# Heads turned inside the value projection, eight light rows made during the attention, casts issued earlier

**Trace summary.** How to read it: one execution, slowest core, us unless ns; L and a number is a source line. 1 busy time by engine, 2 the same in 40 slices (tenths; PEclk the granted TensorE clock), 3 DMA queues, 4 the chain that set the end, 5 groups by cost and what they waited for, 6 DMA issues and landing times.

```text
span 938.6 us, 15200 instructions; the slowest of 8 cores (934.0 to 938.6 us)
## 1 busy us (share of the span) xinstructions
PE 751.0 (80%) x4600; PEld 375.9 (40%) x4674; DVE 508.1 (54%) x1361; ACT 417.6 (44%) x800; POOL 89.4 (10%) x142
## 2 busy tenths in 40 slices
PE   0744688989999999996147686779979999999995
PEld 0722344545555555553023232234334444444442
DVE  3346757777787787787677888887330020100010
ACT  1212246767787875555465545467113400133000
POOL 6111000010000000002111111111202000100001
PEclk9998889999999999999578989899979999999998
DMA  8999992279999991006102365546694002300113
GB/s 171 171 207 207 231 173 71 88 180 113 113 114 113 112 113 26 2 2 105 42 34 81 126 198 191 191 139 227 216 277 163 1 2 44 45 2 1 20 25 45
DMA packets 32977, 102.78 MB, mean 110 GB/s; under 512 B 5377, under 2 KB 6657, under 8 KB 32386
## 3 DMA queue, kind: packets, MB, share of 16 engines
q0 software_dynamic: 17728, 58.99, 40.0%
q1 hardware_dynamic: 14978, 42.80, 12.9%
q10 hardware_dynamic: 192, 0.02, 0.0%
HBM read 108.34 MB, written 46.14 MB: 165 GB/s over the span
## 4 chain that ended last, share of the span: by engine, by line
PE 59%; DVE 14%; issue 13%; ACT 5%; DMA 5%; POOL 1%; DVEq 1%; another core or an unknown queue 1%; ACTq 0%; POOLq 0%
PE pX L1388 6%; PE pCR L1388 6%; PE pVA L1214 6%; PE pX L1256 6%; PE pVB L1216 6%; PE pCR L1256 6%; DMA WVb<-WV 5%; PE pCB L1404 3%; PE pVB L1404 3%; PE pVA L1403 3%; PE pCA L1403 3%; ACT ob L505 3%; DVE p1s L659 1%; PE pT L1186 1%; DVE h2x L1017 1%
## 5 line engine op out<-in xcount | busy, mean ns | idle before, releaser
L1216 PE MATMUL pVB<-WVb,hT 128*128 128x512 bf16 x256 | 99.4, 388 | 0.5 <-issue 0.3
L1214 PE MATMUL pVA<-WVb,hT 128*128 128x512 bf16 x252 | 98.5, 391 | 0.4 <-DVE big L1001 0.3
L1256 PE MATMUL pX<-OWb,ob 128*128 128x512 bf16 x256 | 62.0, 386 | 14.7 <-DVE OWb L898 14.1
L1388 PE MATMUL pX<-OWb,x 128*128 128x512 bf16 x251 | 61.7, 386 | 2.0 <-DVE OWb L1141 1.6
L1151 DVE TENSOR_TENSOR h<-pVA,Rb 128x512 f32<-128x512 f32 x4 | 2.8, 692 | 109.0 <-PE pVB L1406 109.0
L1388 PE MATMUL pCR<-OWb,x 128*128 128x512 bf16 x249 | 60.9, 384 | 0.4
L1256 PE MATMUL pCR<-OWb,ob 128*128 128x512 bf16 x256 | 60.5, 379 | 0.0
L647 ACT ACTIVATE WVb<-pX,hcol 128x512 bf16<-128x512 f32 x16 | 11.0, 687 | 98.1 <-PE pX L1388 98.1
L505 ACT ACTIVATE ob<-pX,bvF 128x128 bf16<-128x128 f32 x128 | 36.5, 368 | 37.3 <-PE pX L1242 37.3
L1256 PEld LDWEIGHTS pX<-OWb,ob 128*128 128x128 bf16 x256 | 25.1, 99 | 45.9 <-issue 16.8
L956 DVE SCALAR_TENSOR_TENSOR big<-x,nm,Rb 128x1024 bf16<-128x1024 f32 x32 | 40.9, 1277 | 0.6 <-DVE nm L938 0.4
(11 more groups left out here) (335 smaller groups left out, 1795.9 us busy)
## 6 DMA issues: line engine op xcount, KB each, us to landing
x<-x_in SPq DMA_DIRECT2D x32, 512.0 KB, 12.4
d_hw<-hw POOLq DMA_DIRECT2D x8, 2048.0 KB, 89.2
y<-x SPq DMA_DIRECT2D x32, 512.0 KB, 5.0
x<-d_hw POOLq DMA_DIRECT2D x8, 2048.0 KB, 14.2
x<-wmod POOLq DMA_DIRECT2D x24, 512.0 KB, 52.4
d_h<-ob SPq DMA_DIRECT2D x16, 256.0 KB, 2.3
WVb<-WV POOLq DMA_DIRECT2D x4, 512.0 KB, 40.1
OWb<-OW POOLq DMA_DIRECT2D x4, 512.0 KB, 71.1
```

What stands on the lines that cost most here:

```text
L1214: e.matmul(T["pVA"], T["hT"][:, j * 128:(j + 1) * 128], T["WVb"][:, j * 1024: j * 1024 + 512], start=(j == 0), stop=(j == 7))
L1216: m = e.matmul(T["pVB"], T["hT"][:, j * 128:(j + 1) * 128], T["WVb"][:, j * 1024 + 512: (j + 1) * 1024], start=(j == 0), stop=(j == 7))
L1256: m = e.matmul(T[bank], T["outT"][:, j * 128:(j + 1) * 128], T["OWb"][:, j * 1024 + half * 512: j * 1024 + half * 512 + 512], start=(j == ...
L1388: m = e.matmul(T["w1ps"][b % 2], T["v_hw1b"][:, at: at + 128], T["hTg"][j][:, s * 512:(s + 1) * 512], start=(s == 0), stop=(s == 7))
```

**Starting point.**

| | us |
|---|---|
| median of 3 runs | 945.97 (945.32 to 947.58) |
| the profiled execution's own time | 940.45 |
| its span on the slowest core | 938.6 |
| PE / DVE / ACT / POOL busy | 751.0 / 508.1 / 417.6 / 89.4 |
| PE, DVE, ACT busy in 440 to 460 us | 2.0, 12.4, 10.7 |
| PE, DVE, ACT busy in 500 to 540 us | 27.5, 34.6, 20.5 |

**Task.**

```python
h = _layernorm(x) * (1 + ca) + sa                     # x is 4096 x 1024 for each core
cross, diag, extra = exp(clip(h@k1 + p1)), exp(clip(h@k2)), exp(clip(h@k3))
values = h @ value_weight                              # 16 heads of 64
num = cumsum(cross * values) * p2e * extra + values * diag
den = cumsum(cross) * p2e * extra + diag
x = x + ga * ((num / den) @ output_weight)
h = _layernorm(x) * (1 + cb) + sb
light = gelu(rms_norm(h) @ light_w1 + b1) @ light_w2 + b2           # all tokens, hidden 512
scores = coor_descent(h @ routing_token, k=1152, n_iters=50)        # then the top 1024 tokens
heavy = gelu(rms_norm(h[top]) @ heavy_w1 + b1) @ heavy_w2 + b2      # hidden 4096
x = x + gb * (light + heavy at the chosen tokens)
```

**Change tried.** In the attention heads_turn(c-1) moves from behind V into V, and the output projection's two halves stand before and behind the sums (cumulate). Rows 0 to 7 of the light part are made in iterations 23 to 31 of the attention in one tile h2 and one bf16 row outbf, stored to d_h, and loaded again for the light part. The light weights are cast to bf16 in DRAM and loaded from there after V. The casts wait for 24 chunks of x and not for 32. The routing takes 36 pops ahead of the light loop and 2 at each of its places instead of 3. Junk outputs and semaphores are moved to suit.

```diff
+NPRE = 8
+PRE_AT = 23
...
-    T["hl"] = (T["outbf"], T["hbf"], T["hT"], T["outT"])
+    T["hl"] = (T["hbf"], T["hT"], T["outT"], T["outbf"])
...
 sp_program:
+    for n in range(NPRE):
+        spill(n)
+    for n in range(4):
+        reload(n)
     e.wait_ge(S["s1"], NCH)
     e.wait_ge(S["sq2"], NCH)
...
+    for n in range(4, NPRE):
+        reload(n)
...
 pool_program:
     for k in range(NXS):
-        e.wait_ge(S["x", k], 16 * (NCH // NXS))
+        e.wait_ge(S["x", k], 16 * (NCH // NXS - 1))
+    e.dma_start(T["d_lw1"], T["lw1"]).then_inc(S["cast1"], 16)
+    e.dma_start(T["d_lw2"], T["lw2"]).then_inc(S["cast1"], 16)
...
+    for n in range(NPRE):
+        inv_norm(n)
+    e.wait_ge(S["vals"], NCH)
+    e.wait_ge(S["cast1"], 96)
+    (v_lw1b and v_lw2b loaded from d_lw1 and d_lw2)
...
 act_program, iteration c:
         if c >= 3:
             second_var(c - 3)
         if c == 20:
             second_rstd(0)
+        if PRE_AT < c <= PRE_AT + NPRE:
+            norm_sq(c - PRE_AT - 1)
...
         if c > 0:
             heads_out(c - 1)
         if c + 1 < NCH:
             turned(c + 1)
...
+        if PRE_AT < c <= PRE_AT + NPRE:
+            norm_scale(c - PRE_AT - 1)
...
-PRE_POPS = 2
-SLOT_POPS = 3
+PRE_POPS = 36
+SLOT_POPS = 2
...
 dve_program:
     def second_scale(n):
-        h = T["h2t"][n % 2]
-        if n == 1:
+        h = T["h2t"][n % 2] if n >= NPRE else T["h2"]
+        if n == 0:
+            e.wait_ge(S["sbr"], 1)
+        if n == NPRE + 1:
             e.wait_ge(S["gb_ev"], 1)
-        if n >= 2:
+        if 1 <= n <= NPRE:
+            e.wait_ge(S["hh"], n)
+        if n > NPRE:
             e.wait_ge(S["hh"], n - 1)
...
         gates(c)
         if c >= 2:
             residual_b(c - 2)
+        if PRE_AT <= c < PRE_AT + NPRE:
+            second_scale(c - PRE_AT)
         shares_open(c)
...
         past_part(c)
...
         if c in RSTD_AT:
             first_shift(RSTD_AT[c])
+        if PRE_AT <= c < PRE_AT + NPRE:
+            second_shift(c - PRE_AT)
...
 pe_program, iteration c:
-        val_proj(c, 4, 8)
+        val_proj(c, 4, 6)
+        if c > 1:
+            heads_turn(c - 1)
+        val_proj(c, 6, 8)
...
-        if c > 0:
-            heads_turn(c - 1)
+            heads_turn(0)
         if c + 1 < NCH:
             turn(c + 1)
-        cumulate(c)
...
         if c > 0:
-            out_project(c - 1)
+            out_project(c - 1, 0)
+        cumulate(c)
+        if c > 0:
+            out_project(c - 1, 1)
...
     def light_transpose(c):
-        e.wait_ge(S["hh"], c + 1)
+        if c < NPRE:
+            e.wait_ge(S[f"rl{c % 4}"], 16 * (c // 4 + 1))
+        else:
+            e.wait_ge(S["hh"], c + 1)
```

More of the change, by code:

```diff
@@ L120, in _declare @@
     d("d_h", [N, D], BF16, kind="Internal")
+    d("d_lw1", [D, DL], BF16, kind="Internal")
+    d("d_lw2", [DL, D], BF16, kind="Internal")
     d("d_hw1", [D, DH], BF16, kind="Internal")
@@ L293, in sp_program, with spill, reload @@
     e.dma_start(T["hcol"], T["lghgF"]).then_inc(S["lg"], 16)
+    def spill(n):
+        e.wait_ge(S["hh"], n + 1)
+        e.dma_start(T["d_h"][n * 128:(n + 1) * 128, :], T["hl"][n % 4] if n >= NPRE else T["outbf"]).then_inc(S[f"sp{n % 4}"], 16)
+    def reload(n):
+        if n < 4:
+            done, count = (("hn_tp", NCH), ("vals", NCH), ("o_b", NCH), (f"sp{(NPRE - 1) % 4}", 16 * ((NPRE - 1) // 4 + 1)))[n]
+            e.wait_ge(S[done], count)
+        else:
+            e.wait_ge(S["l_tp"], n - 3)
+        e.wait_ge(S[f"sp{n % 4}"], 16 * (n // 4 + 1))
+        e.dma_start(T["hl"][n % 4], T["d_h"][n * 128:(n + 1) * 128, :]).then_inc(S[f"rl{n % 4}"], 16)
+    for n in range(NPRE):
+        spill(n)
+    for n in range(4):
+        reload(n)
     e.wait_ge(S["s1"], NCH)
@@ L296, in sp_program @@
     e.dma_start(T["lb2f"], T["lb2"]).then_inc(S["lb2"], 16)
-    e.dma_start(T["lists"], T["c_lists"]).then_inc(S["iota"], 16)
+    e.dma_start(T["lists"], T["c_lists"]).then_inc(S["jsh"], 16)
     e.dma_start(T["jsh"], T["c_jsh"]).then_inc(S["jsh"], 16)
[L300 to L305, removed]
+    for n in range(4, NPRE):
+        reload(n)
     for c in range(NCH):
-        if c + 8 < NCH:
+        if NPRE <= c + 8 < NCH:
             spill(c + 8)
@@ L341, in pool_program @@
         e.dma_start(T["OWb"][:, k * 2048:(k + 1) * 2048].rearrange("p (s o) -> p s o", s=2),
-                    T["OW"][k * 256:(k + 1) * 256, :].rearrange("(s p) o -> p s o", p=128)).then_inc(S[f"ow{k}"], 16)
+                    T["OW"][k * 256:(k + 1) * 256, :].rearrange("(s p) o -> p s o", p=128)).then_inc(S[f"ow{k // 2}"], 16)
     e.wait_ge(S["modf_mm"], 1)
@@ L353, in pool_program @@
         e.dma_start(T["d_hw2"][p * 1024:(p + 1) * 1024, :], T["hw2"][p * 1024:(p + 1) * 1024, :]).then_inc(S["cast2"], 16)
[L355 to L359, removed]
     def inv_norm(n):
@@ L368, in inv_norm @@
         e.tensor_tensor(T["knc"][:, j:j + 1], T["n2g"][:, j:j + 1], T["kcol"][:, 3:4], ALU.pow).then_inc(S["kn"], 1)
-    inv_norm(0)
+    for n in range(NPRE):
+        inv_norm(n)
+    e.wait_ge(S["vals"], NCH)
+    e.wait_ge(S["cast1"], 96)
+    e.dma_start(T["v_lw1b"].rearrange("p (s o) -> p s o", s=8),
+                T["d_lw1"].rearrange("(s p) o -> p s o", p=128)).then_inc(S["lw1"], 16)
+    e.dma_start(T["v_lw2b"].rearrange("p (s o) -> p s o", s=4),
+                T["d_lw2"].rearrange("(s p) o -> p s o", p=128)).then_inc(S["lw2"], 16)
     e.wait_ge(S["car"], NCH - 1)
@@ L374, in pool_program @@
     e.dma_start(T["usqb"], T["c_usq"][:, 128:256]).then_inc(S["usq"], 16)
-    for n in range(1, 9):
-        inv_norm(n)
-    for n in range(9, NCH):
+    for n in range(NPRE, NCH):
         inv_norm(n)
@@ L383, in pool_program @@
                     e.wait_ge(S[f"y{k}"], 16 * (p + 1))
-                e.wait_ge(S["cast1"], 64)
+                e.wait_ge(S["cast1"], 96)
                 e.dma_start(T["v_hw1b"][:, p * 8192:(p + 1) * 8192].rearrange("p (s o) -> p s o", s=8),
@@ L484, in second_var @@
             e.wait_ge(S["sq2"], c)
-        if c >= NCH - 2:
-            e.wait_ge(S["hn_tp"], NCH)
-        e.activation(T["jkA"] if c < NCH - 2 else T["hbf"], xrow(T, c), AF.Square, bias=T["nm"][:, c:c + 1],
+        if c == PRE_AT - 2:
+            e.wait_ge(S["ln_sq"], NCH - NBN)
+        e.activation(T["jkA"] if c < PRE_AT - 2 else T["jkB"], xrow(T, c), AF.Square, bias=T["nm"][:, c:c + 1],
                      accum_out=T["vc"][:, c:c + 1]).then_inc(S["sq2"], 1)
@@ L513, in norm_sq @@
         if n == 0:
-            e.wait_ge(S["sq2"], NCH - 2)
-        if n == 1:
[L516 to L522, removed]
+            e.wait_ge(S["sq2"], PRE_AT - 2)
+        if 1 <= n < NPRE:
+            e.wait_ge(S[f"sp{(n - 1) % 4}"], 16 * ((n - 1) // 4 + 1))
+        if n >= NPRE:
             e.wait_ge(S[f"sp{n % 4}"], 16 * (n // 4))
             e.wait_ge(S["l_tp"], n - 3)
-        e.activation(T["hl"][n % 4], T["h2t"][j], AF.Square, scale=1.0 / 32.0,
+        tile = T["h2t"][j] if n >= NPRE else T["h2"]
+        row = T["hl"][n % 4] if n >= NPRE else T["outbf"]
+        e.activation(row, tile, AF.Square, scale=1.0 / 32.0,
                      accum_out=T["n2c"][:, j:j + 1]).then_inc(S["n2"], 1)
@@ L531, in norm_scale @@
         e.wait_ge(S["n2"], n + 1)
-        e.activation(T["hl"][n % 4], T["h2t"][j], AF.Identity,
+        tile = T["h2t"][j] if n >= NPRE else T["h2"]
+        row = T["hl"][n % 4] if n >= NPRE else T["outbf"]
+        e.activation(row, tile, AF.Identity,
                      scale=T["knc"][:, j:j + 1]).then_inc(S["hh"], 1)
@@ L574, in act_program @@
     second_var(NCH - 2)
-    norm_sq(0)
     second_var(NCH - 1)
     second_rstd(1)
-    norm_scale(0)
     e.wait_ge(S["s1"], NCH)
@@ L581, in act_program @@
     e.activation(T["GBb2"], T["h2x"], AF.Copy, scale=2.0).then_inc(S["gb_ev"], 1)
-    norm_sq(1)
     e.wait_ge(S["es_in"], 1)
@@ L585, in act_program @@
     e.wait_ge(S["es"], 1)
-    e.wait_ge(S["s1"], NCH)
     for q in range(4):
@@ L607, in act_program @@
     e.wait_ge(S["lg"], 16)
[L608 to L619, removed]
+    for c in range(4):
+        stage_h(c)
     light_gelu(0, 0)
     light_gelu(0, 1)
-    norm_sq(6)
-    norm_scale(5)
     stage_h(4)
     light_gelu(0, 2)
-    norm_sq(7)
-    norm_scale(6)
     stage_h(5)
@@ L630, in act_program @@
     norm_sq(8)
-    norm_scale(7)
     stage_h(6)
@@ L674, in routing_dve @@
     e.tensor_scalar(T["vv"], T["es"], T["pTOT"][:, 0:1], None, ALU.min).then_inc(S["rt_own"], own.up())
-    e.wait_ge(S["jsh"], 16)
+    e.wait_ge(S["jsh"], 32)
     for r in range(NDIG):
@@ L717, in routing_dve @@
     e.tensor_copy(T["slot_i32"], T["tF"]).then_inc(S["rt_own"], own.up())
-    e.wait_ge(S["iota"], 16)
     e.wait_ge(S["rt_own"], own.n)
@@ L781 @@
     RSTD_AT[4 * (_g - 1)] = _g
-PRE_POPS = 2
-SLOT_POPS = 3
-PRE_PLACES = 3 * 2 + 4 * 3
-DIG_SLOT = -(-(3 * NITER - PRE_POPS * PRE_PLACES) // (4 * SLOT_POPS))
+PRE_POPS = 36
+SLOT_POPS = 2
```

(34 more changed lines are left out.)

**Forecast.** TensorE was taken to pace the attention, VectorE close behind; under the new order VectorE's loop, then the h2 wait, set the chunk. Sum: 946 - 3 + 58 - 34 - 1 = 966 us, between 950 and 984, slower 0.88.

**After the run.** The edit cost 6.5% of the run time.

The changed kernel takes 1007.57 us (median of 4 runs, the fastest 1004.47) against 945.64 us for the kernel before in the same comparison: a ratio of 1.0649, 95% interval 1.0605 to 1.0694, or 62 us slower. One of the four runs, 1059.13 us, had the cores of one die at a lower granted clock, and the ratio leaves it out. The profiled execution took 1004.47 us, its span on the slowest core 1002.9 us.

The account below looks back on a forecast made before the run.

Parts of the forecast that it names:

- Earlier casts feed nothing on this path: Casts to DRAM issued earlier: claimed to feed nothing on the path that sets the time, so no entry in the sum.
- VectorE may not overwrite h2 until ScalarE has scaled the previous row, 18.2 us a chunk, 57 us: Attention chunks 24 to 30: shares wait for tile h2, 8.1 us more a chunk, 57 us, plus 1 us for chunk 23.
- The new order leaves a period of about 9.95 us and saves 3 us: Attention, TensorE's order: VectorE's loop sets the period, about 9.95 us against 10.1, saving 3 us over 23 chunks.
- the slack of 0.6 us: VectorE's attention loop: 0.6 us taken off the 10.1 us chunk, with the 0.42 wait, before adding 0.85.
- the 0.85 us of head matmuls: TensorE in the attention: head matmuls put between the key sums and the end of V, adding 0.85 us to VectorE's loop.
- 34 us come back before the light loop: Between attention and first light addition: rows ready, addition at about 465 without the eight chunks against 498.6, 34 us less.
- The light loop gives perhaps 1 us more: Light loop behind the first addition: same VectorE work, perhaps 1 us less.
- The strongest way to the other side: Early-row chunks: ScalarE scales early, h2 wait short, each chunk costs only the 1.3 us shift, near 919 us; faster 0.08.

**Why the prediction was right in direction and wrong in size.**

Forecast was 966 us (950 to 984) and slower; measured were 1007.57 us. The main cause of the measured outcome is waits added inside the attention, three of them, and each was taken out alone or put in alone: casts issued too early (29 us came back when they waited for all of x again), a wait for the tile h2 placed ahead of the chunk's shares (25 us came back by moving that instruction to the end of the chunk), and TensorE's new order, the heads turned inside V and the sums between the output halves (8 us when put into the kernel before alone). 29, 25 and 8 make the 62 us; the intervals of the first two are about 5 us wide to each side, so that they meet it exactly is luck. With all three put right the kernel took 942.9 us against 940.9, ratio 1.0009: what the early rows still cost in the attention comes back behind it.

- **Earlier casts feed nothing on this path.** This step of the prediction failed, and it is most of the miss. The prediction counted only what waits for the casts, not what shares the DMA engines with them. Seven loads of x that are issued after the casts landed 152.2 us after their issue, 7.7 before the change. ScalarE, which sums a row of x nine chunks ahead, waited 25.4 us for row 28 and 8.9 for row 29, and the whole kernel with it. With the casts put back alone the kernel took 974.2 us, a ratio of 1.0344 and not 1.0649; the early casts alone, in the kernel before, cost 2.5%, 23 us. The profile before showed what was needed: the DMA engines were full from about 210 to 350 us while the casts ran, and the last loads of x were issued from 186 to 200 us, just ahead of the casts at 204.5 us. After the change the casts were issued from 173.5 us, ahead of these loads.
- **VectorE may not overwrite h2 until ScalarE has scaled the previous row, 18.2 us a chunk, 57 us.** Right in mechanism and size. The seven chunks took 127.7 us against 70.8, 56.9 us more, and VectorE's wait was 7.34 us in the chunk shown. The same instructions with the scale placed later took 14.7 us a chunk and the kernel 25 us less, so the place of the wait is what costs, not only the work. Moving it left 4.6 us a chunk above the kernel before, of which 2.5 are the scale and the shift.
- **The new order leaves a period of about 9.95 us and saves 3 us.** Right in part: VectorE's wait of 0.42 us for the key projection vanishes and V comes later. The size was wrong and so was its sign: chunks took 10.2 us, some of them 10.6, against 10.1, and the order alone made the kernel 8 us slower. The term that failed is the slack of 0.6 us that was to take up the 0.85 us of head matmuls: from the gates to the weighing of V a chunk took 4.70 us where it had taken 4.20, so only 0.35 were taken up. Why some chunks take 10.6 was not looked into.
- **34 us come back before the light loop.** 27.2 came back (59.5 us to 32.3 from the last residual half to the first light addition). The routing iterations took 1.07 us each in a row, not 0.9, and then VectorE waited 4.95 us for TensorE, whose transposes for the next rows waited for ScalarE (2.4 us for its copy out of PSUM, just before).
- **The light loop gives perhaps 1 us more.** It gave 9: it took 178.2 us (571.74 to 749.96) and not 187.5. The first 22 chunks took 141.9 us against 152.0, the rest about the same. A chunk with eight routing steps took about 5.8 us, one with twelve 7.3. The iterations now stretch over 15 chunks instead of 10, and the selection behind them up to chunk 30 instead of 25; as I read it, its last steps now fall behind chunk 22, where VectorE no longer makes rows and has idle time to fill. No run isolates that.
- **The strongest way to the other side** was a short wait for h2, 919 us. It did not occur: the wait was 7.3 us a chunk. The way not seen was a second loss beside the one that was priced.

The sum with what was measured in the two profiled executions: 41.7 us more up to chunk 24 (34.3 of it the waits for x, the rest start and order), 56.9 in chunks 24 to 30, about 2 to the end of the attention, 27.2 back before the loop and 9.3 in it, gives 64; the spans differ by 64.3. The forecast had no entry for the waits for x. Its other entries came to 20 us where the trace has 30: 11 too low for the attention (the order, the start and the end), 7 too much for the return before the loop, 8 too little for the loop itself. The last two errors nearly cancel, which is luck.

What stays open: an early row still costs 4.6 us with the scale late, 2.5 of them VectorE's scale and shift. Which part of the other 2.1 is ScalarE's two passes (they put off the heads and the copy of hT) and which is TensorE's lower granted clock there, no run tells apart. Open too is why ScalarE waited 34.3 us for x in the changed kernel and 22.8 with the early casts alone in the kernel before.

**What to carry to other kernels.**

A transfer that nobody waits for is not free: ask which loads are issued behind it and how far ahead of use they are, and start bulk traffic only when the last load with a date has landed. Filling idle time of an engine with work for later needs a buffer whose release does not come from the end of another engine's program for the same chunk; put the reuse of a single tile at the end of the chunk, where in this kernel the wait for it was nil. When an engine's wait is removed by reordering, look at which wait the next engine gets in its place before adding up tenths of a microsecond.

**What the runs showed of the hardware.**

- Loads from SyncE's queue that were issued behind a backlog of casts crept: in the changed kernel 3.70 MB in 185 us (180 to 365). In that stretch the casts' queue moved 18.35 MB in 720 packets, 25 KB each, and the loads' queue 3.70 MB in 1152 packets, 3.2 KB each; the first took 88.0% of the engines' time and the second 7.8%. The Trainium skill, page "DMA: Bandwidth & Descriptors", section "Queues, rings and completion order", says that an engine takes turns between its queues packet by packet and finishes a whole packet before it switches. With packets eight times as large, such turns leave the loads a small share of the bytes, and the trace agrees as far as the direction goes. It does not show the turns: the loads had 1152 packets and the casts 720 in that stretch, not one for one, and that packet size is the reason was not tried in a run.
- The granted clock of TensorE was 0.83 over chunks 25 to 30 of the changed kernel, where TensorE was busy 72.9 of 109 us, and 1.00 from 220 to 300 us, where it was busy 76.2 of 80. In one of these chunks its matmuls of 512 columns started 0.22 us apart before it stood idle for 5.35 us, and right after that wait 0.4 apart, as at the lower of its two levels.
- In the profiled executions of the two kernels with the casts put back and the new order, TensorE of two cores of eight (2 and 3) was granted 0.81 from 220 to 300 us and was busy all of it, while the other six had 1.00; chunks there took 11.5 us and not 10.2. These profiled executions were the slowest of four of their kernels (983.98 and 959.09 us against medians of 974.23 and 952.24). It does not hang on the new order: in the profiled execution of the kernel with all three put right (957.83 us against 942.89) it was cores 6 and 7, with 0.81 in the same stretch and chunks of 11.8 us where the others took 10.1.
